# The second feed-forward part: tokens rounded within the attention turns, first products in the drain, down products one batch later

**Profile.** One profiled execution on the slowest core, in us unless ns is written; L12 is line 12 of the kernel. 1 busy time (PEld: TensorE's weight loads), 2 busy tenths in 40 slices (PEclk: granted clock), 3 DMA queues, 4 the chain that ended last, 5 costly groups with the idle time before them and its releaser, 6 DMA issues.

```text
span 595.1 us, 10736 instructions
## 1 busy us (share of the span) xinstructions
PE 484.1 (81%) x4003; PEld 326.0 (55%) x4003; DVE 385.5 (65%) x1196; ACT 251.2 (42%) x552; POOL 133.7 (22%) x147
## 2 busy tenths in 40 slices
PE   6557459999999978858637999999999985698984
PEld 3334236766666645633525666766666662465663
DVE  4357538888787754588976555555555546788972
ACT  3322217656756632616621535535535442222220
POOL 2212011354565443202020211211202000112120
PEclk9887659999999977968987999999999997999997
DMA  4877846556536550221034456466255000000000
GB/s 111 183 146 275 246 100 133 133 112 148 125 73 134 115 136 8 66 52 40 1 80 108 124 120 134 108 124 140 66 100 137 7 2 0 1 8 17 9 16 16
DMA packets 42343, 54.37 MB, mean 91 GB/s; under 512 B 19068, under 2 KB 35260, under 8 KB 40718
## 3 DMA queue, kind: packets, MB, share of 16 engines
q1 hardware_dynamic: 42018, 53.15, 38.3%
q10 hardware_dynamic: 272, 0.52, 0.3%
HBM read 40.53 MB, written 12.95 MB: 90 GB/s over the span
## 4 chain that ended last, share of the span: by engine, by line
PE 33%; issue 19%; DVE 17%; ACT 3%; DMA 1%; POOL 1%; SPq 0%; POOLq 0%; ACTq 0%; DVEq 0%
PE psum L1658 4%; PE psum L1404 4%; PE psum L1473 3%; PE psum L1460 3%; PE psum L1675 3%; PE psum L1442 3%; DVE arena L1025 2%; PE psum L1506 2%; PE psum L1421 2%; PE psum L1382 2%; PE psum L1332 1%; DVE arena L1021 1%; PE psum L1666 1%; DVE arena L999 1%; PE psum L1456 1%
## 5 line engine op out<-in xcount | busy, mean ns | idle before, releaser
L1442 PE MATMUL psum<-arena 99*112 99x375 bf16 (+1 forms) x256 | 87.9, 361 | 36.7 <-issue 18.5
L747 ACT ACTIVATE arena<-psum 125x448 f32<-125x448 f32 x192 | 94.0, 543 | 51.3 <-PE psum L1460 50.3
L1025 DVE CUSTOM_DVE_ANT_0 arena<-psum,maskqk 112x375 bf16<-112x375 f32 x128 | 68.4, 546 | 40.7 <-issue 39.1
L1021 DVE TENSOR_REDUCE arena<-psum 112x1 f32<-112x375 f32 x128 | 66.1, 543 | 36.6 <-PE psum L1442 34.0
L530 POOL TENSOR_TENSOR arena<-arena 128x750 f32<-128x750 f32 (+1 forms) x32 | 34.1, 1065 | 228.6 <-ACT arena L715 228.6
L1460 PEld LDWEIGHTS psum<-arena 102*125 102x125 bf16 x768 | 67.9, 142 | 14.1 <-ACT arena L747 3.8
L1460 PE MATMUL psum<-arena 102*125 102x112 bf16 x768 | 72.0, 226 | 2.0 <-ACT arena L747 2.0
L1442 PEld LDWEIGHTS psum<-arena 99*112 99x112 bf16 (+1 forms) x256 | 34.0, 136 | 65.0 <-issue 48.0
L1473 PE MATMUL psum<-arena 125*32 125x112 f32 x1536 | 58.9, 273 | 0.0
L1404 PE MATMUL psum<-arena,w_k 128*128 128x375 f32 x128 | 52.6, 539 | 1.0 <-DVE arena L988 1.0
L1421 PE MATMUL psum<-w_v,arena 128*125 128x256 f32 x192 | 52.3, 398 | 1.1 <-ACT arena L706 1.1
(11 more groups left out here) (193 smaller groups left out, 739.1 us busy)
## 6 DMA issues: line engine op xcount, KB each, us to landing
k_scr<-arena SPq DMA_DIRECT2D x48, 187.5 KB, 2.7
arena<-k_scr SPq DMA_DIRECT2D x16, 562.5 KB, 6.5
arena<-k_scr SPq DMA_DIRECT2D x16, 375.0 KB, 7.6
arena<-in_ctx_n SPq DMA_DIRECT2D x8, 375.0 KB
arena<-k_scr SPq DMA_DIRECT2D x16, 187.5 KB, 8.6
arena<-in_ctx_T SPq DMA_DIRECT2D x8, 375.0 KB, 3.4
q_scr<-arena SPq DMA_DIRECT2D x48, 56.0 KB, 2.7
arena<-q_scr SPq DMA_DIRECT2D x16, 168.0 KB, 3.0
```

The lines of the kernel that those rows point to most:

```text
L747: act.activation(pr[k % NP], t_bank[k % 2][0:KP, 0:GROUP * SQ], ACT.Exp).then_inc(s["p_ready"], 1)
L1021: dve.tensor_reduce(nmax[:, k:k + 1], s_bank[at_bank][0:SQ, 0:SK], AX.X, ALU.max, negate=True).then_inc(s["nmax_ready"], 1)
L1025: dve.tensor_tensor_reduce(masked[at_bank], s_bank[at_bank][0:SQ, 0:SK], maskqk[:, :], 1.0, -2 * INF, ALU.add, ALU.max, accum_out=nmax[:, ...
L1442: pe.matmul(s_bank[at % NS][0:SQ, 0:SK], qx[i][0:rows, k, :], kx[i][0:rows, k, :], start=True, stop=True).then_inc(s["s_mm"], 1)
```

**Old kernel.**

| | us |
|---|---|
| median of 3 runs (lowest, highest) | 597.68 (594.35, 598.79) |
| profiled execution: its time, its span | 596.91, 595.1 |
| span, busy TensorE, VectorE, ScalarE, GpSimd | 484.1, 385.5, 251.2, 133.7 |
| feed-forward part, from the end of the drain to the end | 499.5 to 595.1 |
| steps that round one batch's tokens, alone on VectorE in the drain | 494.99 to 498.59 (3.60) |
| moments of one batch's tokens on VectorE | 499.03 to 499.68 (0.65) |

**Task.**

```python
x = x + jnp.tanh(g_xattn[1]) * _L1_xattn_ref(_layernorm(x), ctx_1024, mask_BxS2_bk0, mask_SxS2_bk1, ...)
x = x + jnp.tanh(g_ffn[1]) * _L1_ffn_ref(_layernorm(x), w_gate, w_up, w_down)
...
def fp4_quant_dequant(x):                      # blocks of 16 along the last dim
    scale = jnp.maximum(jnp.max(jnp.abs(xb), axis=-1, keepdims=True) / 6.0, 1e-12)
    idx = jnp.searchsorted(_MID, jnp.abs(xb / scale))
    return (_GRID[idx] * jnp.sign(xb) * scale).reshape(shape)
...
# _L1_ffn_ref; each product has both factors rounded; gate and up are 704 wide
gate = fp4_linear(x, w_gate)
y = fp4_linear(x, w_up)
h = jax.nn.silu(gate) * y
return fp4_linear(h, w_down)
```

**Change tried.** Batch n's tokens are rounded in turn n+2 of the second layer, in pieces (Z0 to Z7) between the score maxima; ScalarE's part of the norms is item ZR, and GpSimd's scaling stands behind its preparation of the next batch. Batch 6 comes in the drain, batch 7 behind the hidden steps of batches 2 and 3. The rounded tokens have a place for each batch, in memory that the weights had ahead of their transposes. The drain gets the transposes of batch 0's tokens (FZ) and its four gate and up products (FG0 to FG3); the fourth writes another bank. In the pipeline the down product is that of b-2 and stands ahead of the transposes of b-1. ScalarE loads its tables twice more, for batch 7's norm.

```diff
 Z_STEPS, H_STEPS = 10, 9
+Z_PARTS = ((), (), (0, 1), (2, 3, 4), (5,), (6, 7), (8,), (9,))
...
-    ("qh S0 S1 K1 qm S2 V0 S3 kh V1 S4 V2 N0 T0 T1 S5 km T2 T3 S6 PV0 PV1 S7 T4 T5 S8 PV2 PV3 T6 T7 S9 PV4 PV5 "
-     "S10 T8 T9 S11 PV6 PV7 S12 T10 T11 S13 PV8 PV9 S14 PV10 PV11 E S15 D QX A G Q K0 OUT"),
+    ("qh S0 S1 K1 qm S2 V0 S3 kh V1 S4 V2 N0 T0 T1 S5 Z0 km T2 T3 S6 ZR PV0 PV1 S7 Z1 T4 T5 S8 Z2 PV2 PV3 T6 T7 S9 Z3 PV4 PV5 "
+     "S10 Z4 T8 T9 S11 Z5 PV6 PV7 S12 Z6 T10 T11 S13 Z7 PV8 PV9 S14 PV10 PV11 E S15 D QX A G Q K0 OUT"),
...
+    "T0 Z0 T1 T2 ZR T3 PV0 Z1 Z2 PV1 T4 T5 PV2 Z3 Z4 PV3 T6 T7 PV4 Z5 Z6 PV5 T8 T9 PV6 Z7 PV7 T10 T11 PV8 PV9 FZ PV10 PV11 E D FG0 FG1 G FG2 OUT FG3",
...
-        f_z = Fp4Tiles("zstep", Z_STEPS, take, SQ, D)
...
-        f_zq = take(SQ, [D])
...
+        z_at = [0]
+
+        def take_z(parts, dims):
+
+            z_at[0] += dims[0]
+            return w4[2][0:parts, z_at[0] - dims[0]:z_at[0]]
+
+        f_z = Fp4Tiles("zstep", Z_STEPS, take_z, SQ, D)
+        f_zq = [w4[m // FC][0:SQ, m % FC * D:m % FC * D + D] for m in range(NB)]
...
+            def rescale_z(m):
+
+                pool.wait_ge(g1["zstep"], (m + 1) * Z_STEPS)
+                pool.tensor_tensor(f_z.blocks(f_zq[m]), f_z.blocks(f_z.grid), f_z.scale.unsqueeze(2).to_broadcast(f_z.wide), ALU.mult
+                                   ).then_inc(g1["zq_ready"], 1)
...
+                    if l and turn >= 2:
+                        rescale_z(turn - 2)
...
                         elif kind == "TS":
-                            token_deviations(TAIL_NORM[l], 0, NB - 1)
+                            token_deviations(TAIL_NORM, 0, NB - 1)
+                        elif kind == "ZR":
+                            token_deviations(OUTPUT_NORM + n, n, n + 1)
+                        elif kind == "FZ":
+                            move_zT(0)
...
-            token_deviations(TAIL_NORM[1] + 1, NB - 1, NB)
             load_functions(SILU_SET)
-
-            def move_zT(m):
-                act.wait_ge(g1["zT_mm"], m + 1)
-                act.activation(f_zT, banks[6][:, 0:HALF * SQ].rearrange("p (f n) -> p f n", f=HALF), ACT.Copy
-                               ).then_inc(g1["zT_ready"], 1)
-
-            def ffn_iteration(b, behind, here, ahead, far):
-                if here:
+            for b in range(NB + 1):
+                if b < NB:
                     act.wait_ge(g1["gate_mm"], b + 1)
-                    if behind:
+                    if b:
                         act.wait_ge(g1["hstep"], (b - 1) * H_STEPS + 1)
                     act.activation(f_sil.rearrange("p (a n) -> p a n", a=2), psum[0:SQ, 0:2, 0:NF // 2], ACT.Silu
                                    ).then_inc(g1["sil_ready"], 1)
-                if behind:
+                if b + 1 < NB:
+                    move_zT(b + 1)
+                if b == 1:
+                    load_functions(LN_EXP_SET)
+                    token_deviations(OUTPUT_NORM + NB - 1, NB - 1, NB)
+                    load_functions(SILU_SET)
+                if b < NB:
+                    act.wait_ge(g1["hstep"], b * H_STEPS + 6)
+                    act.activation(f_h.const, f_h.norm, ACT.Abs).then_inc(g1["habs_ready"], 1)
+                if b:
                     act.wait_ge(g1["hT_mm"], b)
                     for k, n in ((0, 4), (4, 2)):
                         act.activation(f_hT[:, k:k + n, :], banks[4 + k // 4][:, 0:n * SQ].rearrange("p (f n) -> p f n", f=n), ACT.Copy
                                        ).then_inc(g1["hT_ready"], 1)
-                if ahead:
-                    move_zT(b + 1)
-                if here:
-                    act.wait_ge(g1["hstep"], b * H_STEPS + 6)
-                    act.activation(f_h.const, f_h.norm, ACT.Abs).then_inc(g1["habs_ready"], 1)
-
-            move_zT(0)
-            tiles_pipeline(ffn_iteration)
...
+            def z_step(m, k):
+
+                if k:
+                    dve.wait_ge(g1["zstep"], m * Z_STEPS + k)
+                if k == 1 and m:
+                    dve.wait_ge(g1["zq_ready"], m)
+                q = f_z
+                if k == 0:
+                    done = dve.tensor_scalar(q.src, x[:, m, :], x_mv[:, m, 0:1], ln_r[:, m:m + 1], ALU.subtract, ALU.mult)
+                elif k == 1:
+                    done = dve.tensor_reduce(q.scale, q.blocks(q.src), AX.X, ALU.max, apply_absolute_value=True)
+                elif k == 2:
+                    done = dve.tensor_scalar(q.scale, q.scale, 1.0 / 6.0, 1e-12, ALU.mult, ALU.max)
+                elif k == 3:
+                    done = dve.reciprocal(q.inv, q.scale)
+                elif k == 4:
+                    done = dve.tensor_scalar(q.inv, q.inv, TIES_DOWN, None, ALU.mult)
+                elif k == 5:
+                    done = dve.tensor_tensor(q.blocks(q.norm), q.blocks(q.src), q.inv.unsqueeze(2).to_broadcast(q.wide), ALU.mult)
+                elif k == 6:
+                    done = dve.tensor_scalar(q.const.bitcast(U32), q.norm.bitcast(U32), 0x7FFFFFFF, None, ALU.bitwise_and)
+                elif k == 7:
+                    done = dve.tensor_scalar(q.const, q.const, 1.0, ROUND_FP4, ALU.max, ALU.mult)
+                elif k == 8:
+                    done = dve.scalar_tensor_tensor(q.grid, q.const, 1.0, q.norm, ALU.add, ALU.add)
+                else:
+                    done = dve.scalar_tensor_tensor(q.grid, q.const, 1.0, q.grid, ALU.add, ALU.subtract)
+                done.then_inc(g1["zstep"], 1)
+
+            def output_tokens(m, part):
+
+                if part == 1:
+                    token_norms(OUTPUT_NORM + m, m, m + 1)
+                for k in Z_PARTS[part]:
+                    z_step(m, k)
...
-                            if turn == NB:
-                                token_norms(TAIL_NORM[l], 0, NB - 1)
                             if turn == NB and l == 0:
+                                token_norms(TAIL_NORM, 0, NB - 1)
                                 normalised_tokens(0, NB - 1)
                                 normalised_maximum(0, NB - 1)
-                            elif turn == NB:
-
+                        elif kind == "Z" and k == 0:
+                            dve.wait_ge(s["x_done"], n + 1)
+                            token_moments(n, n + 1)
+                        elif kind == "Z":
+                            output_tokens(n, k)
+                            if turn == NB and k == len(Z_PARTS) - 1:
+
+                                dve.wait_ge(s["kh_ready"], NB)
+                                dve.wait_ge(s["kr_ready"], NB)
+                                dve.wait_ge(s["q_mm"], NB)
+                                dve.wait_ge(s["v_mm"], NB * KC)
                                 dve.memset(f_hq, 0.0).then_inc(g1["pad_ready"], 1)
-                                dve.wait_ge(g1["pad_ready"], 1)
-                                quantise([(f_z, 0)], 0, False)
...
                 dve.wait_ge(g1["down_mm"], m + 1)
...
-                                         gates[0:SQ, 3:4], tokens(m), ALU.mult, ALU.add).then_inc(g1["y_ready"], 1)
...
+                dve.scalar_tensor_tensor(f_o[:, m, :], banks[7][0:SQ, 0:D], gates[0:SQ, 3:4], x[:, m, :], ALU.mult, ALU.add
+                                         ).then_inc(g1["y_ready"], 1)
+
+            def hidden(b):
+
+                q = f_h
+                done = [b * H_STEPS]
+
+                def step_of(instruction):
+
+                    instruction.then_inc(g1["hstep"], 1)
+                    done[0] += 1
+                    dve.wait_ge(g1["hstep"], done[0])
+
+                dve.wait_ge(g1["up_mm"], b + 1)
+                dve.wait_ge(g1["sil_ready"], b + 1)
+                up = psum[0:SQ, 2:7:4, 0:NF // 2] if b == 0 else psum[0:SQ, 2:4, 0:NF // 2]
+                step_of(dve.tensor_tensor(q.src.rearrange("p (a n) -> p a n", a=2), up,
+                                          f_sil.rearrange("p (a n) -> p a n", a=2), ALU.mult))
+                if b:
+                    dve.wait_ge(g1["hqb_ready"], b)
+                    dve.wait_ge(g1["hqa_ready"], b)
+                step_of(dve.tensor_reduce(q.scale, q.blocks(q.src), AX.X, ALU.max, apply_absolute_value=True))
+                step_of(dve.tensor_scalar(q.scale, q.scale, 1.0 / 6.0, 1e-12, ALU.mult, ALU.max))
+                step_of(dve.reciprocal(q.inv, q.scale))
+                step_of(dve.tensor_scalar(q.inv, q.inv, TIES_DOWN, None, ALU.mult))
+                step_of(dve.tensor_tensor(q.blocks(q.norm), q.blocks(q.src), q.inv.unsqueeze(2).to_broadcast(q.wide), ALU.mult))
+                dve.wait_ge(g1["habs_ready"], b + 1)
+                step_of(dve.tensor_scalar(q.const, q.const, 1.0, ROUND_FP4, ALU.max, ALU.mult))
+                step_of(dve.scalar_tensor_tensor(q.grid, q.const, 1.0, q.norm, ALU.add, ALU.add))
+                if b >= 2:
+                    finish(b - 2)
+                step_of(dve.scalar_tensor_tensor(q.grid, q.const, 1.0, q.grid, ALU.add, ALU.subtract))
```

(195 more changed lines are left out.)

1 line of the change is left out of this document (removed), and 1 row of the table DRAIN.

**After the run.** Run time went down by 2.8%.

The changed kernel takes 579.36 us (median of five, 575.78 to 580.35) where the kernel before takes 594.35 (five, 589.68 to 598.79). The ratio is 0.9716, with a 95% interval of 0.9679 to 0.9753: faster by 2.8%, some 17 us of 594. The two medians differ by 15.0 us; their quotient is 0.9748, within that interval.

The account below looks back on a forecast made before the run. TensorE was taken to set the pace in the turns and, at about 8.6 us per batch, the feed-forward part; 9.5 + 6.5 - 1.5 - 1.5 = 13 us, from 597.7 to 584.5 us, 580 to 590 in 8 of 10.

Parts of the forecast that it names:

- hidden chain of batch 0 starts earlier: Drain's end: first gate and up products made in the drain's gaps, done near 499.5; removes 9.5 us.
- seven rounds of the pipeline, without batch 7's rounding: Feed-forward part: a batch costs about 8.6 us instead of about 9.5; 6.5 us gained over seven batches.
- rounding of batch 7's tokens: Feed-forward part: rounding the last batch's tokens behind the third and fourth hidden batch gives back some 1.5 us.
- rounding within the turns: Second layer's attention turns: about 4.7 us of short VectorE pieces per batch, charged only 1 to 2 us over six turns.
- the strongest way to a slower kernel: Turns: score maxima wait behind rounding, six turns cost 28 us against 14.5 saved, 611 us; slower by over 1%: 0.04.
- The two reasons for shorter rounds: Feed-forward part: token chain gone, VectorE needs 8.1 us per batch; TensorE no longer waits for its transposes' copies, about 8.6.

**Why the prediction had the places and the direction right, and the pipeline's pace wrong.**

The prediction was 584.5 us, 580 to 590; the time is 579.36, just under that range. It was counted from 597.7, the median of the kernel before as known then (its sum gives 584.7). Beside the changed kernel, the kernel before took 594.35, so 3.35 of the 5.1 us by which the forecast was too high are the starting time; counted from 594.35, the same 13 us would have given 581.4. The rest is the gain, 15.0 us between the medians and 16.5 in the two traces.

Some words first. A turn of the attention handles one batch; the drain is the last turn, which has no scores of its own; a residual is the last VectorE instruction of a batch's attention. The hidden chain is VectorE's work on the hidden values of one batch in the feed-forward part, and "pipeline" is the time from the hidden chain of batch 0 to that of batch 7. The prediction's four terms against the traces, in us gained:

| term | predicted | measured |
|---|---|---|
| hidden chain of batch 0 starts earlier | 9.5 | 9.62 |
| seven rounds of the pipeline, without batch 7's rounding | 6.5 | 12.4 (66.75 - 54.34) |
| rounding of batch 7's tokens | -1.5 | -4.7 |
| rounding within the turns | -1.5 | -0.87 |
| sum | 13 | 16.5 |

The 54.34 us are the pipeline of the changed kernel with batch 7's rounding left out, in which batch 6's rounded tokens stand in for those of batch 7.

**The main cause.** Of the 16.5 us, 9.62 come at the start, from the last residual to the hidden chain of batch 0 (10.80 us before, 1.18 after). The tokens of batch 0 are now rounded and transposed before the drain ends. Before, GpSimd's scaling, the transposes, a table load and the products, in a stretch with a mean granted clock of 0.65, stood between the last residual and the hidden chain. The other 7.72 come from the pipeline (66.75 us before, 59.03 after). TensorE no longer waits in its rounds for ScalarE's copy of the hidden transposes (4.1 us in six waits before), so VectorE no longer waits for products; and VectorE's own round, rid of the tokens, is 7.81 us, where a kernel that has them still in the pipeline shows 8.71. Either part undone alone takes the whole 7.72 us away: with the down product put back behind its transposes the pipeline took 67.73 us; with the tokens put back into the pipeline, two batches ahead, it took 69.64, because in the new order TensorE then waited for GpSimd's scaled tokens (9.2 us in four waits).

**The turns.** The prediction held that pieces of rounding fit between the score maxima, and that the strongest way to a slower kernel was that they don't. They fit. VectorE's residuals of two neighbouring batches, in the kernel after:

```profile
392.46 0.48 DVE L1121 SCALAR_TENSOR_TENSOR x<-psum,gates,x 112x256 f32<-112x256 f32 x1 [1.11 <-PE psum L1556]
...
415.21 0.48 DVE L1121 SCALAR_TENSOR_TENSOR x<-psum,gates,x 112x256 f32<-112x256 f32 x1 [1.11 <-PE psum L1556]
```

and in the kernel before:

```profile
397.14 0.48 DVE L1078 SCALAR_TENSOR_TENSOR x<-psum,gates,x 112x256 f32<-112x256 f32 x1 [1.11 <-PE psum L1506]
...
419.90 0.48 DVE L1078 SCALAR_TENSOR_TENSOR x<-psum,gates,x 112x256 f32<-112x256 f32 x1 [1.11 <-PE psum L1506]
```

The turn is 22.75 us after and 22.76 before, though VectorE's busy time in it went from 12.93 to 16.27, by 3.34 where the prediction had about 4.7. The 0.87 us come in the last turn with scores and in the drain, where TensorE isn't full, and they aren't rounding alone: the drain also took over the four products of batch 0. With these behind the last projection, the seven turns took 145.14 us, 1.74 less than before the change.

**The start.** The forecast of 9.5 us was right in size, but mostly not for its reason; that it agrees so well is luck. It gave the whole of it to products made in the drain's gaps. With the four products put behind the last projection the hidden chain starts only 1.15 us later, counted from the seventh residual, since the drain is shorter without them and they run at full clock. So most of the gain is there without the gaps: the products then begin at the last residual instead of 3.45 us after it, and take 4.90 us instead of 7.28. How much of that the early rounding and how much the early transposes give was not tried apart.

**The rounds: the step that failed.** The prediction held TensorE for the pace of the pipeline, and priced a round at 8.6 us by adding up the durations of TensorE's groups (4.9, 2.84 and 0.95). Both were off. Groups of products overlap at their ends in the profile: from start to start TensorE's round is 8.10 us. And VectorE, with a hidden chain of 7.81, sets the pace of all steps of the changed kernel; the first two, which finish no batch, take 7.42. TensorE's longer round uses up a lead that it has from batch 7's rounding. In the kernel without that rounding TensorE catches up with VectorE at the end, and the last step is its 8.10. VectorE's round was priced at 8.1 from one step of the kernel before, which had waited 1.28 us for ScalarE's absolute values where the steps after the change wait 0.93.

**Batch 7's tokens: the second size.** The prediction let most of that rounding hide in the slack of a VectorE that waits for TensorE. With VectorE setting the pace there is no such slack: the two steps that hold it take 10.92 and 9.85 us against 7.81, 5.15 more, and leaving it out shortened the pipeline by 4.69. The two errors, a gain put 5.9 us too low and a cost put 3.2 us too low, partly cancel.

**The two reasons for shorter rounds.** The prediction had two: the token chain leaves VectorE, and TensorE no longer waits for the copies of its transposes. The runs show both. The first gains only beside the second, and the second only with tokens that are ready early, which the prediction did not see as a condition. With the new order and the token chain still on VectorE in the pipeline (of five batches, three batches ahead; before the change of six, two ahead), the pipeline takes 61.37 us, 5.38 less than before the change and 8.27 less than with the new order and tokens two batches ahead. With no rounding in the pipeline at all it takes 54.34, another 7.03 less, which is what VectorE's load of those five batches was worth; the rounding of batch 7 gives 4.69 of that back. Why the pipeline with only the down product put back, 67.73, is a microsecond over that of the kernel before was not tried further; its step with batch 7's norm alone is 1.9 us longer than the same step before.

**What to carry to other kernels.**

When an engine takes its work in order, look at what each wait of it stands ahead of: moving one wait out of a round may gain nothing as long as a second one is left in it, so undo each part alone, and both together, before giving either a price. Price a round by the distance from start to start, not by adding up durations, and compare it with the round of every other engine that takes part; the slower one decides whether work added to the other is free.

Small pieces of work can fit into a full stage without lengthening it: here 3.34 us in pieces under 1 us left a turn of 22.75 us as it was. That the three score buffers give TensorE the lead for this is likely, but longer pieces or fewer buffers were not tried.

**What the runs showed of the hardware.**

Waits of 1.6 to 2.3 us on TensorE cost more than their own length. The 12 down products of a batch took 4.53 us behind a wait of 1.59 (with the down product put back behind its transposes), 4.44 behind one of 2.01 (with the tokens put back into the pipeline, two batches ahead) and 4.50 behind one of 2.25 (in the changed kernel, behind batch 7's rounding), and 2.75 to 2.84 us in undisturbed rounds. In the second of these kernels the granted clock is 0.64 in the stretch with the 4.44 us and 1.00 where the next 12 take 2.75. The Trainium skill, page "TensorE: Matmul & The Clock Gate", Part 1, knows two rates of the array, 1.2 and 2.4 GHz, the lower as the default and the higher let through by activity. The traces agree in kind: the groups that took 4.44 to 4.53 us follow idle stretches of TensorE.

The tail of the changed kernel still holds such a wait, in its chain of waits:

```profile
560.98 0.49 DVE arena L1275
561.47 0.14 issue
561.61 5.25 PE psum L1710 x12
566.86 0.59 PE psum L1700 x6
```

The down product of batch 6 waits until VectorE finishes batch 5 (L1275) within the hidden chain of batch 7, 4.03 us in which TensorE is idle, and then takes 5.25 us; the transposes of batch 7's hidden values stand behind it. The tail takes 16.27 us against 16.30 before; whether another place for that finish shortens it was not tried.

Two table loads of ScalarE in the second round, 1.28 us each, cost nothing in the changed kernel: the second is done at 506.47, and ScalarE still waits 0.51 us for the hidden chain behind it. The round takes 7.42 us, as the first does.
